# Memory attention's row look-up: one VectorE operation for all heads, or one per head

### What does this kernel compute?

```python
scores, idx = jax.lax.top_k(sim, PK_TOPK)            # 16 of 64 keys, for each of two halves
index = (idx0[..., :, None] + idx1[..., None, :])    # 16 x 16 pairs
score = (scores[0][..., :, None] + scores[1][..., None, :])
final_scores, pk_idx = jax.lax.top_k(score, FINAL_TOPK)
final_indices = jnp.take_along_axis(index, pk_idx, axis=-1)
final_scores = jax.nn.softmax(final_scores, axis=-1)
...
k = jnp.einsum('bnhk,bnhkd->bnhd', kv_scores, keys_table[ind])
v = jnp.einsum('bnhk,bnhkd->bnhd', kv_scores, values_table[ind])
```

### Which lines change?

The comparison, the product and the sum of `select`, each one VectorE operation over all 8 heads (6,400 elements in each partition), become eight operations each, one per head (800 elements). The operations wait on one another (`link`) only after the last of each eight. What is computed, the buffers and all else stay.

```diff
-                link(dve.tensor_tensor(match[:], cand_no[:].unsqueeze(1).to_broadcast([Q, HEADS * TOP, n_c]),
-                                       flat(best_no[:]).unsqueeze(2).to_broadcast([Q, HEADS * TOP, n_c]), ALU.is_equal))
-                link(dve.tensor_tensor(match[:].rearrange("p (h k) c -> p h k c", h=HEADS),
-                                       match[:].rearrange("p (h k) c -> p h k c", h=HEADS),
-                                       cand_row[:].unsqueeze(2).to_broadcast([Q, HEADS, TOP, n_c]), ALU.mult))
-                link(dve.tensor_reduce(flat(rows_f[:]), match[:], AX_X, ALU.add))
+                by_head = [match[:, h * TOP:(h + 1) * TOP, :] for h in hs_]
+                for h in hs_:
+                    last = dve.tensor_tensor(by_head[h], cand_no[:].unsqueeze(1).to_broadcast([Q, TOP, n_c]),
+                                             best_no[:, h, :].unsqueeze(2).to_broadcast([Q, TOP, n_c]), ALU.is_equal)
+                link(last)
+                for h in hs_:
+                    last = dve.tensor_tensor(by_head[h], by_head[h], cand_row[:, h, :].unsqueeze(1).to_broadcast([Q, TOP, n_c]),
+                                             ALU.mult)
+                link(last)
+                for h in hs_:
+                    last = dve.tensor_reduce(rows_f[:, h, :], by_head[h], AX_X, ALU.add)
+                link(last)
```

### Where does the old version spend its time?

The page is one execution under the profiler, slowest core; times in us unless marked ns, Lnnn a source line. Parts: engine busy times, 40 slices in busy tenths (PEclk is TensorE's granted clock), DMA queues, the critical chain, the costliest instruction groups (busy, mean ns, idle before and its releaser), DMA issues. The chain is left out here.

```text
span 21034.1 us, 355496 instructions
## 1 busy us (share of the span) xinstructions
PE 13617.9 (65%) x124623; PEld 6771.0 (32%) x124623; DVE 14385.8 (68%) x31279; ACT 9892.4 (47%) x13032; POOL 6833.4 (32%) x6158
## 2 busy tenths in 40 slices
PE   4999999999999999999688812223232323231313
PEld 2333333333333333333455502212121212121212
DVE  5888888888888888887455555555555555555553
ACT  2898989898988889897134400000000000000000
POOL 0000000000000000000000067777777777777776
PEclk6999999999999999999588855555555555555555
DMA  0000000000000000000000011111111111111111
GB/s 31 2 2 2 2 2 3 2 3 2 3 2 2 2 2 2 2 2 3 3 1 1 1 41 46 46 47 45 47 46 47 46 47 46 47 46 47 46 46 41
DMA packets 225703, 449.24 MB, mean 21 GB/s; under 512 B 118473, under 2 KB 119185, under 8 KB 223555
## 3 DMA queue, kind: packets, MB, share of 16 engines
q0 software_dynamic: 196608, 403.05, 7.3%
q1 hardware_dynamic: 27052, 20.03, 0.3%
HBM read 419.64 MB, written 1.52 MB: 20 GB/s over the span
## 5 line engine op out<-in xcount | busy, mean ns | idle before, releaser
L968 ACT ACTIVATE l_diff_a<-l_keys,l_qcol 128x742 f32 (+1 forms) x9856 | 8171.6, 906 | 921.2 <-PE l_p_dist L516 856.3
L799 DVE TENSOR_SCALAR l_diff_v<-l_keys,l_qcol 128x742 f32 (+1 forms) x13888 | 7494.3, 603 | 1238.7 <-PE l_p_dist L516 1066.7
L516 PE MATMUL l_p_dist<-l_diff_a,l_sel_a 128*32 128x371 f32 x39424 | 8054.8, 477 | 10.4 <-issue 9.5
L516 PE MATMUL l_p_dist<-l_diff_v,l_sel_v 128*32 128x371 f32 x55552 | 7849.0, 477 | 95.8 <-DVE l_diff_v L799 93.8
L1656 POOL DMA_INDIRECT mem_got<-in_L_ffn_table_dram,mem_rows x6144 | 6818.2, 1110 | 2008.2 <-issue 1946.7
L516 PEld LDWEIGHTS l_p_dist<-l_diff_v,l_sel_v 128*32 128x32 f32 x55552 | 2657.1, 109 | 4190.2 <-issue 3621.7
L1098 POOL IOTA moe_ids_int<- 106x56 int32 x1 | 0.2, 192 | 9932.4 <-POOLq L291 9932.4
L1878 DVE TENSOR_TENSOR mem_got<-mem_got,mem_share 128x2048 f32<-128x2048 f32 x384 | 883.3, 2300 | 3058.0 <-DMA mem_got<-in_L_ffn_table_dram,mem_rows 3043.0
L1704 PE MATMUL mem_p_t<-ident,mem_probs 128*128 128x128 f32 x1344 | 375.7, 426 | 3956.5 <-ACT mem_probs L1986 3954.7
L516 PEld LDWEIGHTS l_p_dist<-l_diff_a,l_sel_a 128*32 128x32 f32 x39424 | 2621.1, 109 | 110.4 <-issue 108.0
L1986 ACT ACTIVATE mem_probs<-mem_p_s,mem_top 128x128 f32<-128x128 f32 (+5 forms) x384 | 243.8, 635 | 4413.2 <-DVE mem_top L1888 4413.2
(11 more groups left out here) (404 smaller groups left out, 13085.7 us busy)
## 6 DMA issues: line engine op xcount, KB each, us to landing
mem_got<-in_L_ffn_table_dram,mem_rows POOLq DMA_INDIRECT x6144, 2.5
tok_windows<-in_x_dram SPq DMA_DIRECT2D x8, 1669.5 KB
tok_frames<-in_x_dram SPq DMA_DIRECT2D x8, 187.5 KB
out_dram<-H SPq DMA_DIRECT2D x1, 1484.0 KB
den_before<-den_xn SPq DMA_DIRECT2D x1, 1470.0 KB
moe_w<-in_L_ffn_W_dram SPq DMA_DIRECT2D x2, 256.0 KB
l_wq_in<-in_L_attn_wqv_w_dram SPq DMA_DIRECT2D x2, 128.0 KB
l_wv_in<-in_L_attn_wqv_w_dram SPq DMA_DIRECT2D x1, 256.0 KB
```

What stands on the lines that cost most here:

```text
L516: last = pe.matmul(p_dist[32 * g:32 * g + 32, base + half * BANK:base + half * BANK + HALF], weights, tile[:, half * HALF:(half + 1) * HAL ...
L799: dve.tensor_scalar(diff_v[:, k % V_RING, :], keys[:, h, :], qcol[:, h, pair:pair + 1], 0.0, ALU.subtract, ALU.min).then_inc(s["tiles_v"], 1)
L968: act.activation(diff_a[:, k % A_RING, :], keys[:, h, :], ACT.Relu, bias=qcol[:, h, pair:pair + 1], scale=-1.0).then_inc(s["tiles_a"], 1)
```

### How fast was the old version?

| | |
|---|---|
| time, median of 3 runs | 21037.32 us (21021.87 to 21055.69) |
| profiled execution, its own time | 21036.28 us |
| its span | 21034.1 us |
| VectorE busy, whole span | 14385.8 us (68%) |
| GpSimd busy, whole span | 6833.4 us (32%) |
| comparison, product and sum, each | 48 operations of 6.82 us, the first at 12150.0 us, the last at 20668.8 us |
| gathers | 6144 issues, from 12171.8 to 20919.2 us |

### What was predicted before the run?

GpSimd's issue of the gathers was taken to bound memory attention. Of 12.1 us lost per tile 4.9 would remain; the 7.2 us saved, in 47 tiles 340 us, gave 20,690 us, range 20,590 to 20,800.

### What happened to the run time?

Change in run time: -1.6%.

The changed kernel took 20681.88 us, median of 4 runs (20678.71 to 20717.49), against 21029.6 us before in the same comparison: a ratio of 0.9838, 95% interval 0.9821 to 0.9855. The median is 348 us lower. The profiled execution took 20681.76 us, its span is 20680.0 us.

A forecast was written before the change was run, and what follows sets the result against it.

The forecast's parts named there:

- The bound: Memory attention, from about 12.15 ms on: GpSimd's issue of 6,144 indirect transfers in 48 tiles, one each 1.25 us, bounds it.
- The hold: Beside comparison and multiplication: an issue waits for the end of a VectorE operation with two SBUF inputs, 12.1 us lost per tile.
- The boundary: Between VectorE operations queued back to back in the selection: an issue gets in, as one of 0.95 us did.
- fourteen tiny additions: Small VectorE additions of candidates: the issue at 14997.29, in their middle, took 0.95 us, so issues get in between queued operations.
- The rival: In the split operations: GpSimd is held for each whole run of eight, 1.3 us more per tile, 21,100 us; slower: chance 0.08.
- The rhythm: In the split operations: an issue waits for the second boundary, 1.86 us, losing 0.6 us; 8 issues lose 4.9 us.
- VectorE's own time: In memory attention: VectorE mostly waits for gathered rows, so about 1.7 us longer per tile is off the path.

### Why was the prediction right?

The main cause of the gain is that GpSimd's gather issues are held for less time by VectorE's two-input operations: the time that issues lost beside the comparison and the product (what each took beyond an undisturbed 0.944 us) fell from 567.8 to 218.7 us in the traces. That is 349 us, and the median time fell by 348.

The bound. The prediction put the end on GpSimd's 6,144 issues, 1.25 us apart. That held: the chain that ended last after the change still has 29% of the span on them, and the stretch from the first to the last issue shortened by 365.8 us while VectorE's busy time in it rose from 4743 to 4804 us.

The hold. The prediction read from one issue of 7.41 and one of 6.56 us a tile that an issue waits until the two-input operation beside it ends. With the sum alone in eight operations the kernel took 0.9997 of the time before, and both long issues stayed: a sum, with one input, holds nothing, and its split gives nothing. Nor is it the kind of operation: beside a product with one input in PSUM and one in SBUF the issues took 0.94 to 0.95 us, as if alone. The Trainium skill, SBUF — State Buffer, "Who interferes with whom", says that a VectorE instruction with two SBUF inputs contends with a GpSimd instruction that reads SBUF, and that a tensor reduction on trn2 does not; the issue here reads its row numbers (`mem_rows`) from SBUF, and the traces agree, with 6.5 us lost beside the comparison and none beside the sum.

The boundary. The step taken from fourteen tiny additions, that an issue gets in between queued operations, was the least certain and it held for large ones: eight issues get in beside the sixteen operations of a tile, where two had before. The rival, that GpSimd is held for a whole run of eight, would have given 21,100 us.

The rhythm. The prediction counted 1.25 us from the boundary that lets an issue in to the next issue's request, so that every second boundary lets one in; it had 0.93 us for an operation, 1.86 us for an issue and 4.9 us lost a tile. Measured are 0.90, 1.80 and 4.7 us. That it is the rhythm, and not the number of boundaries, is shown by comparison and product in five operations each, 1.40 us apart: fewer boundaries, and yet the time fell further, to 0.979 of the time before (0.9838 with eight), since most issues met the very next boundary and lost 0.15 us. With comparison and product in two halves each, 3.40 us apart, the kernel took 0.9932.

VectorE's own time. The prediction said that its longer work (1.4 us a tile; 1.7 had been forecast) is off the path. For so little that is so: the waits of GpSimd for VectorE did not grow (61.5 us before, 32.9 after). As a rule it was too wide. With the eight sums done twice, 7.3 us more a tile, the one execution lost 69 us from first to last issue, of which 44 us are six waits of 7.4 us just behind edges between batches, where GpSimd has used up its four buffers.

What the prediction did not have. GpSimd's idle time fell by 27.5 us, the weighing of gathered rows held issues 11.4 us longer, and the tail, from the last issue to the end, grew by 11.7 us. The first and the last go with the granted clock of TensorE at the edges between batches and in the tail, 0.50 or in part 1.0. GpSimd's waits for a free buffer stood at the edges that stayed at 0.50 (1.2 GHz), six of seven before and three of seven after. Why the clock rose at one edge and not at another stays open; nothing was run on it. These three come to 4 us net. That they nearly cancel is luck, and part of why the forecast of 20,690 us came so near the 20,682 measured; the other part is the size of the hold, 340 us forecast to be saved and 349 measured.

### What carries over to other kernels?

Where GpSimd's issues set the pace, look in its timeline for issues that end a fixed time after a VectorE operation, and cut those operations, and only those: here the ones with two inputs from SBUF. What an issue loses is set by how the operations' spacing stands to the time until the next issue asks, here 1.25 us: with operations 1.40 us apart, a little over that, the issues lost 2.6 us a tile, with 0.90 us apart 4.7 us, with 3.40 us apart 9.7 us, and whole 12.1 us. Work off the path is free only while the buffers ahead of it last; look at the edges between batches before calling it free.

### What was not expected of the hardware?

The issues lock onto the operations' rhythm: behind the first of a run, most started 1.80 us apart beside operations that come every 0.90 us, 1.40 beside those every 1.40, and 3.40 beside those every 3.40. The first issue beside a comparison began 0.22 us behind it in all 47 selections with split operations, whatever their length, so it lost nearly the whole operation (1.15 us of 1.40, 3.15 of 3.40) and not half of it.

Where this fixed start comes from can be read in the trace. Just ahead of the comparison VectorE makes a short copy. In the changed kernel these are the first copy, ahead of all gathers, and one beside them:

```profile
12148.31 0.22 DVE L1861 CAST mem_best_no<-mem_best_at 128x128 f32<-128x128 uint32 x1
...
15061.67 0.45 DVE L1861 CAST mem_best_no<-mem_best_at 128x128 f32<-128x128 uint32 x1
```

The second took 0.45 us in place of 0.22 and ended at 15062.12, 0.05 us after the end of an issue (15061.13, 0.94 us); so did the copies of all 47 selections beside gathers. Here, it seems, VectorE waits for GpSimd. The comparison then starts 0.04 us behind the copy, and the next issue 0.30 us behind the last one, so the two always meet in the same order. No run was made on this.
